# Attention and routed experts on one core: gate sides stored one by one in the setup, routing constants loaded in the attention loop

### Which function is being tuned?

```python
def _L0_xattn_ref(queries, keys, values, boxes, Wq, bq, Wk, bk, Wv, bv, Wo, bo, Wg, bg):
    emb = box_relational_embedding(boxes)     # sin and cos of 100 * log distances and size ratios
    g = jax.nn.relu(jnp.einsum('bnmd,hd->bhnm', emb, Wg) + bg[None, :, None, None])
    ...
    a = jnp.einsum('bhqd,bhkd->bhqk', q, k) / jnp.sqrt(jnp.float32(D_K))
    mn = jax.nn.softmax(jnp.log(jnp.clip(g, 1e-06, None)) + a, axis=-1)
    out = jnp.einsum('bhqk,bhkd->bqhd', mn, v).reshape(b, nq, H * D_V)
    return out @ Wo.T + bo

def _L0_ffn_ref(x, gate_w, bias, up_w, up_b, down_w, down_b, sw_up, sb_up, sw_down, sb_down):
    scores = jax.nn.sigmoid(xf @ gate_w + bias)
    top_scores, top_idx = jax.lax.top_k(scores, K)
    top_scores = top_scores / (jnp.sum(top_scores, axis=-1, keepdims=True) + 1e-06)
    ...                                       # 8 experts, 2 for each token, and a shared expert
    return out / (jnp.max(jnp.abs(out), axis=-1, keepdims=True) + 1e-06)

x = x + _L0_xattn_ref(_layernorm(x), ctx, ctx, boxes, ...)    # 128 batches of 64 tokens, 128 wide, 16 heads
x = x + _L0_ffn_ref(_layernorm(x), ...)
```

### Which lines change?

The setup stores each gate side when it is made (three stores for each of five sides) instead of three stores of five sides at the end; the order of the work on all engines in the setup is changed, the copies of the value bias move from VectorE to GpSimd, and the second high part is copied from the first. The four constants of the routing are loaded while the attention loop runs, into tiles kept for the whole kernel. In the routing the gates are computed behind the destinations. The count that loop work waits for is now `STORED = 3 * 5 * 16`. Semaphore and tile declarations are left out below.

```diff
@@ -200,6 +201,15 @@
                     sp.dma_start(keys[b * S:(b + 1) * S, :, :].rearrange("p (c t) m -> p c (t m)", c=2),
                                  ktab[b, :, at(j, 2), :].rearrange("c t n -> c (t n)").partition_broadcast(S)).then_inc(keys_ld, 16)
 
+            def store_rows(f):
+                for k in range(3):
+                    sp.dma_start(qk[:, 5 * k + f].rearrange("b g n -> b (g n)"), side[k][:, f].rearrange("p g n -> p (g n)")).then_inc(qk_st, 16)
+
+            def store_side(f):
+                sp.wait_ge(khi_s, 2 * f + 2)
+                sp.wait_ge(klo_s, f + 1)
+                store_rows(f)
+
             def load_inputs(t, u):
                 sp.dma_start(xt[:, u, :], d["x"][at(t, P), :]).then_inc(x_ld[u], 16)
                 sp.dma_start(ct[:, u, :], d["ctxT"][:, at(t, P)]).then_inc(c_ld[u], 16)
...
@@ -230,20 +240,21 @@
             load_inputs(1, 1)
             sp.dma_start(bob[:, :], d["bo"].partition_broadcast(P)).then_inc(cld, 16)
             sp.dma_start(kron[:, :], d["kron"]).then_inc(cld, 16)
+            sp.wait_ge(part_s, 5)
+            store_side(0)
             sp.wait_ge(dif_s, 1)
             load_keys(1)
-            for t in range(2):
-                turn_x(t, t)
-            sp.wait_ge(part_s, 5)
+            turn_x(0, 0)
+            store_side(1)
             sp.wait_ge(bias_s, 8)
             sp.wait_ge(one_s, 3)
-            sp.wait_ge(khi_s, 8)
-            sp.wait_ge(klo_s, 4)
-            for k in range(3):
-                sp.dma_start(qk[:, 5 * k:5 * (k + 1)].rearrange("b r g n -> b (r g n)"), side[k].rearrange("p f g n -> p (f g n)")).then_inc(qk_st, 16)
+            store_rows(4)
+            store_side(2)
+            turn_x(1, 1)
+            store_side(3)
             sp.wait_ge(dif_s, 2)
             load_keys(2)
-            sp.wait_ge(qk_st, 48)
+            sp.wait_ge(qk_st, STORED)
 
             def body(t, u, i, first, last):
                 if not early(t, 2):
...
@@ -261,8 +272,14 @@
                 if u == 1 and exists(i + 3):
                     sp.wait_ge(dif_s, i + 3)
                     load_keys(i + 3)
+                if isinstance(t, int) and t == 3:
+                    sp.dma_start(w["gate_w"][:, :], d["gate_w"]).then_inc(route_ld, 16)
+                    sp.dma_start(w["gate_b"][:, :], d["gate_b"].partition_broadcast(P)).then_inc(route_ld, 16)
+                    sp.dma_start(w["numbers"][:, :], d["numbers"].partition_broadcast(P)).then_inc(route_ld, 16)
+                    sp.dma_start(w["ids"][:, :, :], d["ids"]).then_inc(route_ld, 16)
 
             run_pairs(sp, T, body, TAIL)
+            sp.wait_ge(route_ld, 64)
 
         @block.gpsimd
         def _(pool):
...
@@ -280,12 +297,14 @@
                 pool.tensor_tensor(pa[:, :, :], wave[:, c, 1 - s:2 - s, :].to_broadcast([P, H, S]),
                                    gw[:, 2 + c, :].unsqueeze(2).to_broadcast([P, H, S]), ALU.mult).then_inc(first_s, 1)
 
-            def norm_x(t, u, i):
+            def inverse_deviation(t, u):
                 pool.wait_ge(stats, 2 * t + 2)
                 hold(pool, w["held_pool"])
                 pool.tensor_scalar(var[:, u, :], mv[:, u, 1:2], LN_EPS, None, ALU.add).then_inc(rstd, 1)
                 pool.wait_ge(rstd, 2 * t + 1)
                 pool.tensor_tensor(rs[:, u, :], var[:, u, :], w["minus_half"][:, :], ALU.pow).then_inc(rstd, 1)
+
+            def norm_x(t, u, i):
                 pool.wait_ge(rstd, 2 * t + 2)
                 if not early(t, 2):
                     pool.wait_ge(xt_ld[u], 16 * i)
...
@@ -325,20 +344,26 @@
             pool.memset(w["quarter"][:, :], pi / 2).then_inc(cst, 1)
             for k in range(3):
                 pool.memset(side[k][:, 4, :, 256:320], 1.0).then_inc(one_s, 1)
+            pool.wait_ge(qld, 16)
+            for j in range(HP):
+                pool.tensor_copy(bvs[:, j, :], bcols[:, 2, j:j + 1].to_broadcast([P, P])).then_inc(spread, 1)
             pool.wait_ge(wave_s, 2)
             pool.wait_ge(gld, 16)
             weigh(0)
+            inverse_deviation(0, 0)
+            weigh(1)
             differences(0)
-            weigh(1)
+            norm_x(0, 0, 0)
+            split_ctx(0, 0, 0)
+            weigh(2)
             pool.wait_ge(bias_s, 5)
             for k in range(3):
                 pool.tensor_copy(side[k][:, 4, :, 0:256].rearrange("p g (h m) -> p g h m", h=H),
                                  bpart[:, k, :].unsqueeze(1).unsqueeze(3).to_broadcast([P, NB, H, 16])).then_inc(bias_s, 1)
-            weigh(2)
             weigh(3)
-            for t in range(2):
-                norm_x(t, t, 0)
-                split_ctx(t, t, 0)
+            inverse_deviation(1, 1)
+            norm_x(1, 1, 0)
+            split_ctx(1, 1, 0)
             differences(1)
             pool.wait_ge(ydone, 1)
 
...
@@ -372,12 +398,15 @@
                 dve.wait_ge(rnd_s, j + 1)
                 dve.scalar_tensor_tensor(flat(turn[:, :, :]), flat(whole[:, :, :]), ROUND, flat(turn[:, :, :]), ALU.subtract, ALU.subtract).then_inc(frc_s, 1)
 
-            def gate_side(f):
+            def second_product(f):
                 c, s = f // 2, f % 2
                 if f:
                     dve.wait_ge(key_s, f)
                 dve.tensor_tensor(pb[:, :, :], wave[:, c, s:s + 1, :].to_broadcast([P, H, S]),
                                   gw[:, 6 + c, :].unsqueeze(2).to_broadcast([P, H, S]), ALU.mult).then_inc(second_s, 1)
+
+            def gate_side(f):
+                s = f % 2
                 if f >= 2:
                     dve.wait_ge(khi_s, 2 * (f - 1))
                     dve.wait_ge(klo_s, f - 1)
...
@@ -475,39 +504,41 @@
             dve.wait_ge(bias_s, 4)
             dve.tensor_copy(bpart[:, 2, :], brest[:, 1, :]).then_inc(bias_s, 1)
 
+            tile_stats(0, 0, 0)
+            mean_of(0, 0)
             dve.wait_ge(wave_s, 2)
-            gate_side(0)
-            dve.wait_ge(qld, 16)
-            clip(0)
-            for j in range(HP):
-                dve.tensor_copy(bvs[:, j, :], bcols[:, 2, j:j + 1].to_broadcast([P, P])).then_inc(spread, 1)
+            second_product(0)
             waves = wave[:, :, :, :].rearrange("p c s m -> p (c s) m")
             dve.tensor_copy(qhi[:, :, :], waves).then_inc(part_s, 1)
             dve.wait_ge(part_s, 1)
             dve.tensor_tensor(qlo[:, :, :], waves, qhi[:, :, :], ALU.subtract).then_inc(part_s, 1)
-            side_low(0)
-            gate_side(1)
             dve.wait_ge(part_s, 2)
             for k, part in enumerate((qhi, qlo, qhi)):
                 dve.tensor_copy(side[k][:, 0:4, :, 256:320], part[:, :, :].unsqueeze(2).to_broadcast([P, 4, NB, S])).then_inc(part_s, 1)
-            fractions(0)
+            gate_side(0)
+            second_product(1)
+            side_low(0)
+            gate_side(1)
+            second_product(2)
+            tile_stats(1, 1, 0)
+            mean_of(1, 1)
             dve.wait_ge(high, 1)
             dve.tensor_tensor(amap[:, 1, :], wkq, amap[:, 0, :], ALU.subtract).then_inc(low, 1)
             side_low(1)
-            gate_side(2)
-            for t in range(2):
-                tile_stats(t, t, 0)
-                mean_of(t, t)
-            side_low(2)
-            gate_side(3)
-            side_low(3)
             dve.wait_ge(cld, 32)
             dve.wait_ge(folded, 1)
             dve.tensor_tensor(ybias[:, :], yb, bob[:, :], ALU.add).then_inc(ydone, 1)
+            clip(0)
+            gate_side(2)
+            second_product(3)
+            fractions(0)
+            side_low(2)
+            gate_side(3)
             dve.wait_ge(high, 2)
             dve.tensor_tensor(bmap[:, 1, :], maps, bmap[:, 0, :], ALU.subtract).then_inc(low, 1)
+            side_low(3)
+            keys_out(0)
             clip(1)
-            keys_out(0)
             fractions(1)
 
             def body(t, u, i, first, last):
...
@@ -584,8 +615,9 @@
 
             def side_high(f):
                 act.wait_ge(key_s, f + 1)
-                for k in range(2):
-                    act.activation(side[k][:, f, :, 0:256], kf[:, f % 2].rearrange("p h (m g) -> p g (h m)", g=NB), ACT.Copy).then_inc(khi_s, 1)
+                act.activation(side[0][:, f, :, 0:256], kf[:, f % 2].rearrange("p h (m g) -> p g (h m)", g=NB), ACT.Copy).then_inc(khi_s, 1)
+                act.wait_ge(khi_s, 2 * f + 1)
+                act.activation(side[1][:, f, :, 0:256], side[0][:, f, :, 0:256], ACT.Copy).then_inc(khi_s, 1)
 
             def turned_out(t, u):
                 act.wait_ge(fT_s, t + 1)
...
@@ -611,16 +643,16 @@
             act.wait_ge(turn_s, 5)
             act.activation(wave[:, :, 0, :], bturn[:, :, :], ACT.Sin, scale=-SIN_SCALE).then_inc(wave_s, 1)
             act.activation(wave[:, :, 1, :], babs[:, :, :], ACT.Sin, bias=w["quarter"][:, 0:1], scale=-SIN_SCALE).then_inc(wave_s, 1)
+            act.wait_ge(kld, 32)
+            act.activation(amap[:, 0, :], wkq, ACT.Copy).then_inc(high, 1)
```

(38 more changed lines are left out.)

### Where does the old version spend its time?

One profiled execution on the slowest core, in us unless ns is written; L12 is line 12 of the kernel. 1 busy time (PEld: TensorE's weight loads), 2 busy tenths in 40 slices (PEclk: granted clock), 3 DMA queues, 4 the chain that ended last, 5 costly groups with the idle time before them and its releaser, 6 DMA issues. The chain is left out here.

```text
span 1216.5 us, 49800 instructions
## 1 busy us (share of the span) xinstructions
PE 1058.7 (87%) x17892; PEld 854.0 (70%) x17911; DVE 972.3 (80%) x1802; ACT 808.3 (66%) x1434; POOL 695.3 (57%) x963
## 2 busy tenths in 40 slices
PE   2269999999999999999999994667787999999768
PEld 1248888887878888888878773555565888898723
DVE  6758988888888889888888876847587678888637
ACT  4547777777777777777777755667765555555456
POOL 3436565555555565655555541777774577777700
PEclk9679999999999999999999997569799999999979
DMA  3332111111111111111111104643231444444367
GB/s 111 125 88 43 39 40 37 39 39 38 42 34 42 38 42 36 40 37 39 39 39 41 33 20 138 145 96 69 75 88 34 72 96 91 93 92 93 54 181 234
DMA packets 181335, 84.33 MB, mean 69 GB/s; under 512 B 110350, under 2 KB 174865, under 8 KB 180884
## 3 DMA queue, kind: packets, MB, share of 16 engines
q1 hardware_dynamic: 172564, 66.59, 23.0%
q0 software_dynamic: 8704, 16.87, 4.8%
HBM read 38.33 MB, written 28.26 MB: 55 GB/s over the span
## 5 line engine op out<-in xcount | busy, mean ns | idle before, releaser
L314 POOL TENSOR_TENSOR logits<-logits,inverse_sums 128x512 f32<-128x512 f32 x128 | 136.2, 1085 | 163.2 <-DVE inverse_sums L544 163.2
L604 ACT ACTIVATE mapped_values<-ring_psum 128x512 f32<-128x512 f32 x256 | 152.8, 597 | 105.2 <-PE ring_psum L706 95.5
L880 POOL DMA_INDIRECT results_dram<-e_y,e_numbers x144 | 158.4, 1100 | 70.4 <-issue 42.6
L896 ACT ACTIVATE e_hidden<-e_up_psum,up_biases 128x256 f32<-128x256 f32 x288 | 112.8, 474 | 98.8 <-PE e_up_psum L925 94.1
L706 PE MATMUL ring_psum<-value_map_parts,ctxT_parts 128*64 128x512 bf16 x1536 | 178.0, 381 | 0.0
L411 DVE TENSOR_TENSOR keys_and_queries<-ring_psum,bias_cols 128x512 f32<-128x512 f32 x256 | 164.8, 682 | 2.8 <-PE ring_psum L692 0.8
L1076 POOL DMA_INDIRECT slots_dram<-m_rows,rows_to_fill x128 | 133.1, 1040 | 51.8 <-issue 37.2
L706 PEld LDWEIGHTS ring_psum<-value_map_parts,ctxT_parts 128*64 128x64 bf16 x1536 | 89.4, 111 | 64.8 <-issue 1.8
L517 DVE TENSOR_REDUCE row_maximum<-scores_and_gates_psum 128x8 f32<-128x512 f32 x128 | 82.5, 686 | 57.9 <-PE scores_and_gates_psum L720 57.9
L759 PE MATMUL out_psum<-mapped_values,probs_turned_sb 128*64 128x128 f32 x2048 | 125.9, 276 | 0.7 <-ACT probs_turned_sb L599 0.7
L759 PEld LDWEIGHTS out_psum<-mapped_values,probs_turned_sb 128*64 128x64 f32 x2048 | 110.5, 137 | 11.7 <-issue 10.8
(11 more groups left out here) (220 smaller groups left out, 2893.0 us busy)
## 6 DMA issues: line engine op xcount, KB each, us to landing
c_results<-results_dram SPq DMA_DIRECT2D x16, 512.0 KB, 4.0
gate_sides_tile<-gate_sides_dram SPq DMA_DIRECT2D x256, 18.8 KB, 1.7
x_tile<-in_x SPq DMA_DIRECT2D x64, 64.0 KB
ctxT_tile<-in_ctxT SPq DMA_DIRECT2D x64, 64.0 KB, 1.9
key_centres<-key_table_dram SPq DMA_DIRECT2D x64, 64.0 KB, 3.9
x_again<-in_x SPq DMA_DIRECT2D x64, 64.0 KB, 1.8
out<-c_out SPq DMA_DIRECT2D x16, 256.0 KB, 3.5
gate_sides_dram<-x_sb SPq DMA_DIRECT2D x2, 1600.0 KB, 9.1
```

Of the source, the lines that this page charges most:

```text
L314: pool.tensor_tensor(z[:, u, heads, :], z[:, u, heads, :], inv[:, u, heads].unsqueeze(2).to_broadcast([P, HP, S]), ALU.mult).then_inc(p_s, 1)
L604: act.activation(vp[:, n // 2, n % 2 * K4:(n % 2 + 1) * K4, :], ring[n % 3][:, :, :], ACT.Copy).then_inc(ve_s, 1)
L880: pool.indirect_dma_start(results, bass.IndirectOffsetOnAxis(idn[:, q, k:k + 1], 0), y[:, q, k, :], None, bounds_check=2 * T * P - 1, oob_ ...
L896: ins = act.activation(hid[:, u, j, :], ph[:, u, j, :], ACT.Gelu, bias=w["up_bias"][:, bass.ds(e, 1), j:j + 1].rearrange("p e j -> p (e j)"))
```

### How fast was the old version?

| | before |
|---|---|
| median of 3 runs | 1217.54 us (1215.5 to 1218.06) |
| profiled execution | 1218.23 us, span 1216.5 us |
| busy: PE, DVE, ACT, POOL | 1058.7 (87%), 972.3 (80%), 808.3 (66%), 695.3 us (57%) |
| granted TensorE clock, mean | 0.937 |
| gate sides stored: size of one of the three parts | 1600 KB |

### What did the forecast say?

The prediction took the attention loop's start to be bound by the gate sides' landing in DRAM. Shorter wait 12, earlier last side 7 and routing 0.5 summed to about 19 us, giving 1198 us, range 1193 to 1205.

### What happened to the run time?

Run time went down by 1.1%.

| | before | after |
|---|---|---|
| median | 1217.24 us (1215.5 to 1218.06, 4 runs) | 1202.71 us (1201.11 to 1204.06, 4 runs) |
| ratio to before | | 0.9885, 95% interval 0.9866 to 0.9903 |
| profiled execution | 1218.23 us, span 1216.5 us | 1201.11 us, span 1199.4 us |
| granted TensorE clock, mean | 0.937 | 0.941 |

The change takes 14.5 us off the median, 1.2%, and the interval of the ratio is clear of 1.

A forecast was written before the change was run, and what follows sets the result against it.

The forecast's parts named there:

- the loop's start is held by the landing of the stores: Start of the attention loop: it cannot start before the gate sides lie in DRAM; what comes off there comes off the end.
- The way to end slower that it named: Attention loop: another order of DMA and engines costs 0.4 us in each of 64 tiles, 26 us, giving 1224 us; slower 0.03.
- the wait behind the last side: End of the setup: storing sides one by one shrinks this wait from 18 us to about 6, a gain of 12 us.
- the last 1 MB: Stores left behind the last side: about 1 MB, 3 us at the rate of before, about 5 with issue and latency.
- the last side comes at 41 us: Setup: reordered copies and products bring the last gate side at 41 us instead of 48, a gain of 7 us.
- The high copies: Setup, ScalarE: each pair of copies of 3.9 us becomes one of 2 and one of about 1 reading packed bf16.
- the bias copies: Setup: VectorE gives 3.69 us of bias copies to an idle GpSimd.
- the x work of the first tile on GpSimd: Setup: GpSimd's x work sits between two first products and takes back some of the earlier side's gain; no separate size given.
- the routing edits: Routing stage: the copy and table load move up about 1 us, gates push the shared expert; net gain 0.5 us.
- The copy and the table load: Routing stage: only ScalarE's copy and the table load behind it move up, about 1 us; logits not ready before 748.8.

### Why was the prediction right on the way and the range, and 4.7 us too fast?

The main cause of the outcome: the 4.9 MB of gate sides, which the setup writes to DRAM and the attention loop reads back, took 15 us to land, all behind the last side; the loop's loads waited for them and VectorE stood idle for 13 us. Now four fifths of the bytes (12 of 15 stores) are issued before the last side is complete. Storing side by side, with the other engines in the order of the kernel before, took the kernel from 1217.5 to 1203.4 us, 14.1 us; the whole change gives 14.5. A part of the 14.1 that was not measured by itself comes from SyncE issuing the last stores ahead of the second transpose of x, 3.2 us earlier. With everything else of the change and the three large stores put back, the kernel took 1212.0 us.

- The prediction said that the loop's start is held by the landing of the stores and that what comes off there comes off the end. Right: the row maxima of the second tile came 16.7 us earlier and the last output tile 17.1 us earlier in the profiled executions. The way to end slower that it named, a loop that costs 0.4 us more in each tile, did not occur: the lead at the loop's end is 16.7 us too.
- It said that the wait behind the last side shrinks from 18 us to about 6, a gain of 12. It shrank to 4.0, a gain of 14.1: the last 1 MB landed 3.9 us behind the issue of its first store, where 5 had been allowed for.
- It said that the last side comes at 41 us, 7 us earlier. This is the term of the sum that was mis-sized: it came at 44.3, 3.8 us earlier. The high copies did become 2.0 and 1.06 us as estimated, and the bias copies left VectorE. Each side is a sum (`key_side`), two parts that ScalarE copies from it and a last part that VectorE makes. The lead was made and then lost: the second side was complete 7.6 us earlier than before (27.37 against 34.99 us), the third only 2.4 (39.11 against 41.55), the last 3.8. Two things stand between the second and the third side. The first is the x work of the first tile on GpSimd, which now lies between two first products, and which takes much longer beside a busy VectorE. The timeline of GpSimd after has these rows:

```profile
17.98 2.22 POOL L291 TENSOR_TENSOR distances<-key_centres,centres 128x256 f32<-128x256 f32 x1
20.20 1.77 POOL L312 TENSOR_SCALAR x_norm<-x_tile,mean_var,rstd 128x128 f32<-128x128 f32 x1
...
23.29 2.35 POOL L325 CAST ctxT_parts<-ctxT_tile 128x128 bf16<-128x128 f32 x1
...
25.72 1.90 POOL L327 TENSOR_TENSOR ctxT_parts<-ctxT_tile,ctxT_parts 128x128 bf16<-128x128 f32 x1
27.58 2.08 POOL L297 TENSOR_TENSOR first_product<-waves,gate_weight_rows 128x1024 f32<-128x1024 f32 x1
```

  Before, the same distances, cast and subtraction took 0.61, 0.29 and 0.42 us. The third of the four first products so began at 27.58 and VectorE waited 1.96 us for it. The prediction named this work and priced it too low. The second thing, which it did not name, is three VectorE instructions on `turns` and `whole_turns`. They stood ahead of the last part of the second side before, and now stand ahead of that of the third:

```profile
31.76 1.94 DVE L405 TENSOR_TENSOR second_product<-waves,gate_weight_rows 128x1024 f32<-128x1024 f32 x1
33.62 1.25 DVE L395 SCALAR_TENSOR_TENSOR turns<-distances,turn_offsets 128x256 f32<-128x256 f32 x1
34.90 1.87 DVE L397 TENSOR_SCALAR whole_turns<-turns 128x256 f32<-128x256 f32 x1
36.81 0.43 DVE L399 SCALAR_TENSOR_TENSOR turns<-whole_turns,turns 128x256 f32<-128x256 f32 x1
37.15 1.96 DVE L422 TENSOR_TENSOR gate_sides_third<-key_side,x_sb 128x1024 bf16<-128x1024 f32 x1
```

  The sum of the third side was ready at 31.72 us, and its last part began 5.4 us later. In the kernel before that distance was 2.1 us:

```profile
36.25 1.23 DVE L387 TENSOR_TENSOR key_side<-first_product,second_product 128x1024 f32<-128x1024 f32 x1
...
39.58 1.97 DVE L393 TENSOR_TENSOR gate_sides_third<-key_side,x_sb 128x1024 bf16<-128x1024 f32 x1 [1.06 <-ACT x_sb L588]
```

  The first two of the three instructions took 0.41 and 0.29 us before, and 1.25 and 1.87 here, beside GpSimd's copies and its fourth first product. Of the 5.2 us of lead that went, 1.9 went up to the sum of the third side (ready at 31.72 against 37.48) and 3.3 between that sum and its last part. That these two things ate the lead is read from the trace; no run moved either of them.
- The prediction added the two terms, the shorter wait and the earlier side. For SyncE they add: 14.1 and 3.8 make the 17.9 us by which it goes on earlier. In the kernel's time they do not: the split stores alone gave 14.1, the new order with large stores 5.5, both 14.5. A part of this is counted twice, because each of the two kernels also frees SyncE from the second transpose of x, which held the stores for 3 us before. The rest is lost on the way. On top of the split stores the new order lets SyncE go on 3.9 us earlier (48.29 against 52.24), but the x tile reaches VectorE only 3.0 us earlier, the last sum of the loop comes 2.4 us earlier, and the medians differ by 0.7, which the spread of the executions covers.
- It had no term for the landing of the loop's next x tile. That took 3.9 us instead of 1.9, so the loop's start moved 15.8 us where SyncE's moved 17.9. Issuing that tile 2.9 us earlier made VectorE only 0.4 us earlier.
- It put the routing edits at 0.5 us. With the changed setup and the routing of the kernel before, the kernel took 1201.8 against 1202.7 us: nothing. The copy and the table load did move up and the first scatter with them, by 1.5 us. But the shared expert is the last to end in that block, and its last result came 195.9 us behind the loop's last sum where it came 196.0 us behind before. The gates are computed at 776.13 us now, right ahead of its first low part at 776.49.
- Added up, 14.1 and 3.8 less the 2.1 of the slower x tile make the 15.8 us of the loop's start, against the 19 that were forecast for the whole; the medians show 14.5. The forecast's two large terms err in opposite directions, 2.1 us too little for the wait and 3.2 too much for the earlier side, so a part of its closeness is luck.

The Trainium skill, Perfetto Trace Analysis, § DMA Optimizations, says that splitting a DMA may let some of it start sooner, and may let the whole task complete sooner if the DMA engines are generally idle. The trace agrees: the mean DMA share between 29 and 39 us was 0.00 before and 0.77 with the split stores alone, and the kernel took 14.1 us less.

### What carries over to other kernels?

When a stage ends by writing a large result that the next stage reads, look at the DMA row of the stretch in which it is computed: if it is empty, store each part as soon as it exists, before rearranging any engine's work. Price a reordering with the durations that instructions have beside a busy neighbour, not with those they have alone. Before an edit that moves the first link of a chain, look in the trace for the chain that ends the block: here the first scatter moved by 1.5 us and the end of the block did not.

### What did the runs show of the hardware that was not expected?

VectorE and GpSimd instructions that run beside each other can be several times longer than alone. Timeline of the changed kernel, a first product of GpSimd and a small cast of VectorE that starts beside it:

```profile
9.19 2.93 POOL L297 TENSOR_TENSOR first_product<-waves,gate_weight_rows 128x1024 f32<-128x1024 f32 x1 [1.91 <-ACT waves L645]
10.28 1.99 DVE L512 CAST query_high<-waves 128x256 bf16<-128x256 f32 x1
```

The cast took 0.28 us in the kernel before; here it ends at 12.27, 0.15 us behind the product's end at 12.12. The Trainium skill, SBUF — State Buffer, § SBUF: two separate sides, says that VectorE and GpSimd share a pair of SBUF ports, that a VectorE instruction in a 2-port mode or with two SBUF inputs and a GpSimd instruction exclude each other there, that the one that starts first has the pair for its whole instruction, and that the other blocks fully. By that rule the cast, if it ran in such a mode, should wait for the product's end, and the trace agrees. The same distance shows a second time: the `whole_turns` instruction of VectorE that took 1.87 us instead of 0.29 ended at 36.77, 0.15 us behind a first product of GpSimd (34.56 to 36.62).

The smaller stores were not slower for the bytes they move. With the split stores alone, nine stores of 320 KB moved 295 GB/s on the mean of 29 to 39 us, gaps between the sides included, at a DMA share of 0.77; the 1600 KB stores of the kernel before moved 339 GB/s between 51 and 66 us, at 0.86. Divided by the shares, an estimate, that is 383 and 394 GB/s. Between 32.5 and 34.8 us, where the DMA engines had no gap, the small ones moved 392.

The granted TensorE clock at the first gates of the loop differs between the kernels. The windows of the changed kernel (stretch, its length and PE busy, granted clock, DMA share, GB/s):

```profile
51.00:56.00 5.00, 1.21 (x22) 1.00 0.31 74
56.00:58.00 2.00, 1.36 (x36) 0.82 0.31 87
58.00:60.00 2.00, 2.00 (x38) 0.50 0.26 51
60.00:62.00 2.00, 2.00 (x18) 0.83 0.20 48
```

and of the kernel with the split stores alone:

```profile
57.00:59.00 2.00, 0.78 (x14) 1.00 0.35 69
59.00:61.00 2.00, 1.40 (x52) 1.00 0.41 110
```

In the changed kernel TensorE stood idle for 4.4 us in front of a map of x, waiting for VectorE, and ran the 32 gate matmuls of the first tile at the lower level, 1.2 GHz, in 1.08 us; in the kernel with the split stores alone they ran at 2.4 GHz in 0.66 us. Against the kernel with the split stores alone, the changed one is 3.0 us ahead at the third x tile (54.50 against 57.46) and only 1.6 at the row maxima of the second tile (63.14 against 64.78). The lower clock may have taken a part of that; how much was not measured.
